# Loading turned one-hots and one-hots by single iterations in the three mask stages of a graph-network kernel

## The chip, the core and the metric

The kernel runs on one core of a Trainium2 chip. The metric is the device time of one execution in microseconds (us). An engine below is TensorE (PE), VectorE (DVE), ScalarE (ACT), GpSimd (POOL) or SyncE (SP); SP issues the plain transfers and POOL the gathers, and both kinds run on the core's 16 DMA engines.

## The reference

The model is four graph layers on 6250 nodes and 200,000 edges with 64 features. The third layer, three rounds of an attention over the edges, is where the change lies. One round, cut to what matters:

```
f1 = relu(x[row] @ nb_W[l] + nb_b[l])
f2 = relu(x[col] @ self_W[l] + self_b[l])
h = relu(concatenate([f1, f2], axis=1) @ att1_W[l] + att1_b[l])
log_alpha = (h @ att2_W[l] + att2_b[l])[:, 0]
mask = clip(sigmoid(log_alpha) * (ZETA - GAMMA) + GAMMA, 0.0, 1.0)
rowsum = segment_sum(mask, row, num_segments=n) + 1e-06
```

The products with the weights are taken over nodes before this stage. The stage itself adds the two node parts of each edge, takes the inner product with `att2_W`, makes the mask of each edge, and sums the masks by row.

## The kernel before

The edges stand sorted by row block (128 nodes) in 288 iterations (`IT`) of 7 chunks (`BATCH`) of 128 edges. Four iterations are a quad (`QUADS` = 72), three quads a round of 12 buffers. A chunk's one-hot matrix (edge by node of its block) and its turned form lie in DRAM as `hot_s` and `turned_s`; per partition an iteration has 1792 bytes of one-hots (bf16) and 896 bytes of turned ones (fp8).

`stage_masks` runs once in each of the three rounds (`l` = 0, 1, 2). Its engines work in loops of their own, ordered by semaphores:

- SP loads the turned one-hots (L1931) and the one-hots (L1935) a quad at a time, three quads of each deep. At the last iteration of quad q it waits until PE has used the turned ones of that quad (`part`) and loads those of quad q+3; then it waits until PE has collected quad q-3 (`summed`) and loads the one-hots of quad q.
- PE spreads the row part of an iteration to its edges with 21 matmuls (L2016) into one of four PSUM buffers, which ACT must have emptied (`laid`). After the last iteration of quad q it runs `collect` of quad q-3: 28 small matmuls (L2004) that sum the masks by node, for which it waits on the one-hots (`hot_came`) and on DVE's masks (`masked`).
- ACT copies an iteration's gather index (L1967) and the PSUM tile (L1970) into one of 12 `cols` buffers, stages the next row part, and once a quad takes the sigmoid.
- POOL gathers 128 rows of 1792 bytes from `cols_all` and adds them to what stands in `cols` (L1958).
- DVE makes the logits from the sum (L2049, L2054), and once a quad the masks (L2039 to L2041 and the split into bf16 parts).

`each12` writes a loop of 12 iterations per round with a head of `first` iterations and a tail written out.

Of the kernel before, what the change touches and what calls it, by code (L numbers as in the profile page):

```python
# [5 lines left out]
fp32 = mybir.dt.float32  # L6
# [30 lines left out]
IT = NBT  # L37
# [3 lines left out]
QUADS = IT // 4  # L41
# [85 lines left out]
def add_zeros(nc, m, sums, first):  # L127


    flat = sums.rearrange("p b f -> p (b f)")  # L130
    for c in range(0, flat.shape[1], 512):
        last = nc.tensor.matmul(flat[:, c:min(c + 512, flat.shape[1])], m.zeros_b[:, 0:P], m.zeros_b[:, 0:min(512, flat.shape[1] - c)],
                                start=first, stop=not first)
    return last


def block_of(table, block):

    return table[:, bass.ds(block, 1), :].rearrange("p a f -> p (a f)")
# [28 lines left out]
def as_words(hots):  # L168


    return hots.rearrange("p t n -> p (t n)").bitcast(fp32).rearrange("p (b w) -> p b w", b=1)
# [17 lines left out]
        step(it, it % 4, it // 4, it + 1 < IT, o)  # L189


def each12(eng, step, first=0, o=None, per=0):


    for it in range(first):
        step(it, it // 4 % 3, it % 4, it // 12, True, o)
    rounds = (IT - first - 2) // 12
    start = 0 if o is None else o.n
    with eng.Fori(0, rounds) as k:
        order = None if o is None else Order(eng, o.sem, per, k, start)  # L200
        for n in range(first, first + 12):
            step(k * 12 + n, n // 4 % 3, n % 4, k + n // 12, True, order)
        assert o is None or order.n == order.last, (order.n, order.last)
    if o is not None:
        o.n = start + rounds * per
    for it in range(first + rounds * 12, IT):
        step(it, it // 4 % 3, it % 4, it // 12, it + 1 < IT, o)


def look_ahead(it, n):  # L210

    return not isinstance(it, int) or it + n < IT
# [1208 lines left out]
def stage_conv_messages(nc, m, dst3, scale, acc):  # L1421
# [5 lines left out]
    with ctx:  # L1427
# [19 lines left out]
        with nc.Block() as block:  # L1447
            @block.sync
            def _(sp):
                def load_turned(it, i):  # L1450
                    sp.dma_start(as_words(turned[:, i, :, :]),
                                 m.turned_d[:, bass.ds(it, 1), :]).then_inc(turned_came[i], 16)

                def load(it, n):
                    sp.dma_start(v[:, n, :, :].rearrange("p (b c) w -> p b (c w)", c=C),
                                 m.rows_d[:, bass.ds(it, 1), 0:C * W]).then_inc(u_came[n], 16)

                def step(it, s, i, k, more, _):
                    if look_ahead(it, 12):
                        sp.wait_ge(spread, it + 9)  # L1460
                        load_turned(it + 12, i)
                    if look_ahead(it, 12):
                        sp.wait_ge(weighed, it + 3)
                        load(it + 12, s * 4 + i)
                for i in range(4):
                    load_turned(i, i)
                    load(i, i)
                for n in range(4, 12):
                    load(n, n)
                for x in range(4, 12):  # L1470
                    sp.wait_ge(spread, x - 3)
                    load_turned(x, x % 4)
                each12(sp, step)
# [44 lines left out]
            def _(act):  # L1518
# [49 lines left out]
                soften(0, 0)  # L1568
                close(4, 1)
                each12(act, step)  # L1570

            @block.vector
# [324 lines left out]
def stage_masks(nc, m, l, row_part3, mask, rowsum):  # L1897
# [5 lines left out]
    with ctx:  # L1903
        def sem(n):
            return ctx.sem(f"{name}_{n}")

        def sb(n, s, d=fp32):
            return ctx.enter_context(nc.sbuf_tensor(f"{name}_{n}", s, d))
        turned = sb("turned", [P, 3, 4, BATCH, P], fp8)
        onehot = sb("onehot", [P, 3, 4, BATCH, P], bf16)  # L1910
# [8 lines left out]
        first = sb("first", [P, 1])  # L1919
        part_ps = [ctx.enter_context(nc.psum_tensor(f"{name}_part_ps{j}", [P, 8, F], fp32))[:, 0:BATCH, :] for j in range(4)]  # L1920
        sums = ctx.enter_context(nc.psum_tensor(f"{name}_sums_ps", [P, 512], fp32))[:, 0:3 * NB].rearrange("p (b c) -> p b c", c=3)
        came, hot_came = [sem(f"came{s}") for s in range(3)], [sem(f"hot_came{s}") for s in range(3)]
        arrived = [sem(f"arrived{n}") for n in range(12)]
        indexed, part, laid, hid, logits, opened, masked, summed, order, gate = (sem(n) for n in (
            "indexed", "part", "laid", "hid", "logits", "opened", "masked", "summed", "order", "gate"))
        table = m.cols_all.rearrange("p n w -> (p n) w")
        with nc.Block() as block:
            @block.sync
            def _(sp):
                def load(quad, s):  # L1930
                    sp.dma_start(turned[:, s, :, :, :].rearrange("p i t n -> p (i t n)").bitcast(fp32).rearrange("p (b w) -> p b w", b=4),  # L1931
                                 m.turned_s[:, bass.ds(quad * 4, 4), :]).then_inc(came[s], 16)

                def load_hot(quad, s):
                    sp.dma_start(onehot[:, s, :, :, :].rearrange("p i t n -> p (i t n)").bitcast(fp32).rearrange("p (b w) -> p b w", b=4),  # L1935
                                 m.hot_s[:, bass.ds(quad * 4, 4), :]).then_inc(hot_came[s], 16)

                def step(it, s, i, k, more, _):
                    if i == 3 and look_ahead(it, 12):
                        sp.wait_ge(part, it + 1)  # L1940
                        load(k * 3 + s + 3, s)
                    if i == 3 and (not isinstance(it, int) or it > 11):
                        sp.wait_ge(summed, k * 3 + s - 2)
                        load_hot(k * 3 + s, s)
                for s in range(3):
                    load(s, s)
                for s in range(3):
                    load_hot(s, s)
                each12(sp, step, first=12)

            @block.gpsimd
            def _(pool):
                def step(it, s, i, k, more, _):
                    n = s * 4 + i
                    pool.wait_ge(indexed, it + 1)
                    pool.wait_ge(laid, it + 5)
                    pool.sem_inc(gate, 1)
                    nc.gpsimd.indirect_dma_start(cols[:, n, :], None, table, bass.IndirectOffsetOnAxis(index[:, n, :], 0),  # L1958
                                                 compute_op=ALU.add).then_inc(arrived[n], 16)
                each12(pool, step)  # L1960
# [31 lines left out]
            @block.tensor  # L1992
            def _(pe):
                quads = Blocks(nc, pe, m.table_s)
                add_zeros(nc, m, sums, True)

                def collect(quad, s, k):
                    pe.wait_ge(hot_came[s], k * 16 + 16)
                    pe.wait_ge(masked, quad + 1)
                    pe.sem_inc(gate, 1)  # L2000
                    for h in range(4):
                        blocks = quads.of(quad * 4 + h, h)
                        for t in range(BATCH):
                            last = nc.tensor.matmul(block_of(sums, blocks[0]), onehot[:, s, h, t, :], mask3[:, s, h * BATCH + t, :],  # L2004
                                                    start=False, stop=False)
                    last.then_inc(summed, 1)

                def step(it, s, i, k, more, _):
                    pe.wait_ge(staged, it + 1)
                    if i == 0:  # L2010
                        pe.wait_ge(came[s], k * 16 + 16)
                    pe.wait_ge(laid, it + 1)
                    pe.sem_inc(gate, 1)
                    for t in range(BATCH):
                        for n in range(3):
                            last = nc.tensor.matmul(part_ps[i][:, t, :], turned[:, s, i, t, :], now[:, i, n, :],  # L2016
                                                    start=n == 0, stop=n == 2)
                    last.then_inc(part, 1)
                    if i == 3 and (not isinstance(it, int) or it > 11):
                        collect(k * 3 + s - 3, s, k - 1)  # L2020
                each12(pe, step, first=12)
                for s in range(3):
                    collect(QUADS - 3 + s, s, KQ - 1)
                add_zeros(nc, m, sums, False).then_inc(summed, 1)
# [385 lines left out]
```

## Time and profile before

| what | value |
|---|---|
| time, median of 3 runs | 13434.62 us (13433.39 to 13440.18) |
| profiled execution, its own time | 13429.55 us |
| its span, first to last instruction | 13427.9 us |
| the three mask stages, first to last gather | 7404.1 to 7977.4, 9160.5 to 9733.2, 10919.0 to 11490.0 us |
| POOL busy in 400 us of the first mask stage | 318.0 us |
| PE, DVE, ACT busy in the same 400 us | 256.6, 309.7, 185.1 us |
| share of the 16 DMA engines, same 400 us | 1.09 |

The share of the DMA engines is the time that packets took, divided by 16 times the stretch. Packets of two queues overlap a little on one engine, so it can pass 1. Queue q0 is POOL's, q1 is SP's. In the list of issues the size is given as the profile counts it.

### The profile page before, as it was taken

Reading aid. Unit: us, or ns where it says so; the run is one execution under the profiler, and the core shown is the slowest. Engines: PE = TensorE matmul, PEld = TensorE weight load, DVE = VectorE, ACT = ScalarE, POOL = GpSimd, SP = SyncE. Lnnn points to the kernel's source line nnn. Section 1 sums busy time; section 2 is a strip of 40 time slices with the busy share of each in tenths; the row PEclk is TensorE's granted clock in tenths of the full one; section 3 lists DMA queues with packets and bytes.
Section 4 is the critical chain, followed back from the end, with each engine's and each line's share of the span. In section 5 each row is a group of like instructions: output and inputs, shape, how many; then the busy total and the mean of one; then the engine's idle time right before and its main releaser. Section 6 shows DMA issues by size and latency. Waiting matters only on the chain. (4 is left out here: it accounts for less than half of the span.)

```text
span 13427.9 us, 435110 instructions
## 1 busy us (share of the span) xinstructions
PE 8386.1 (62%) x149095; PEld 7781.2 (58%) x149106; DVE 8123.5 (60%) x16922; ACT 7153.5 (53%) x19126; POOL 4953.9 (37%) x4482
## 2 busy tenths in 40 slices
PE   6333333368865557995776656766667666666776
PEld 5333333358854447885666656666656566565765
DVE  5666666668889999981551762725717437256056
ACT  0111111158865558986106448975479764697510
POOL 2666666633310001110540751515705238143044
PEclk8555555579988889998559668587685686855965
DMA  5444442259977768987757999779987799976986
GB/s 191 144 146 137 140 144 80 74 179 344 344 242 201 202 188 284 323 280 269 250 170 284 286 263 335 256 250 306 281 324 258 220 328 289 309 270 189 403 284 190
DMA packets 1274842, 3241.39 MB, mean 241 GB/s; under 512 B 374794, under 2 KB 771652, under 8 KB 1263522
## 3 DMA queue, kind: packets, MB, share of 16 engines
q1 hardware_dynamic: 899278, 2289.91, 48.2%
q0 software_dynamic: 331264, 823.09, 23.9%
q10 hardware_dynamic: 44116, 125.96, 3.1%
q8 instruction: 113, 1.85, 0.1%
q14 instruction: 71, 0.58, 0.0%
HBM read 2042.53 MB, written 1129.76 MB: 236 GB/s over the span
## 5 line engine op out<-in xcount | busy, mean ns | idle before, releaser
L521 POOL DMA_INDIRECT rows_s<-place_rec,place_index x1568 | 1619.1, 1033 | 933.7 <-issue 534.5
L1958 POOL DMA_INDIRECT mask_cols<-cols_all,mask_index x864 | 1370.2, 1586 | 1329.1 <-ACT mask_index L1967 1127.5
L2119 ACT ACTIVATE hop_parts<-hop_x,mask 128x64 f32<-128x64 f32 x6048 | 1524.2, 335 | 6.5 <-issue 2.4
L2103 POOL DMA_INDIRECT hop_x<-cols_all,hop_index x864 | 824.4, 954 | 1632.0 <-ACT hop_index L2110 971.9
L596 PE MATMUL place_slot_ps<-place_runs,place_oh_turned 50*128 50x100 f32 x3136 | 733.6, 421 | 1103.9 <-DVE place_runs L635 785.1
L2159 PE MATMUL hop_sums_ps<-hop_parts,hop_onehot 128*128 128x64 bf16 x18144 | 1115.3, 240 | 467.3 <-DVE hop_parts L2138 392.0
L596 PEld LDWEIGHTS place_slot_ps<-place_runs,place_oh_turned 50*128 50x128 f32 x3136 | 686.6, 327 | 1136.9 <-issue 1136.6
L2159 PEld LDWEIGHTS hop_sums_ps<-hop_parts,hop_onehot 128*128 128x128 bf16 x18144 | 982.6, 129 | 602.3 <-issue 601.2
L2135 DVE TENSOR_TENSOR hop_parts<-hop_parts 128x448 f32<-128x448 f32 x864 | 540.3, 625 | 1201.5 <-ACT hop_parts L2119 1039.4
L2049 DVE SCALAR_TENSOR_TENSOR mask_hidden<-mask_cols,att 128x448 f32<-128x448 f32 x864 | 538.6, 623 | 1087.5 <-DMA mask_cols<-cols_all,mask_index 990.6
L550 ACT COPY place_pair_now<-place_pair 128x8 f32 x196 | 38.7, 197 | 1934.6 <-issue 1921.4
L2016 PE MATMUL mask_part_ps<-mask_now,mask_turned 128*128 128x64 bf16 x18144 | 916.4, 231 | 37.0 <-issue 22.2
L1970 ACT COPY mask_cols<-mask_part_ps 128x448 f32<-128x448 f32 x864 | 460.0, 532 | 865.3 <-PE mask_part_ps L2016 710.3
L2016 PEld LDWEIGHTS mask_part_ps<-mask_now,mask_turned 128*128 128x128 fp8e4 x18144 | 889.7, 124 | 44.4 <-issue 43.5
L1478 POOL DMA_DIRECT2D cm_onehot<-hot_d x288 | 152.1, 528 | 2027.9 <-POOLq L104 1230.0
L1687 PE MATMUL hop_in_rows_ps<-hop_in_now,hop_in_turned 128*128 128x64 bf16 x18144 | 574.1, 194 | 278.7 <-DMA hop_in_turned<-turned_d 137.7
L1687 PE MATMUL att_in_rows_ps<-att_in_now,att_in_turned 128*128 128x64 bf16 x18144 | 574.0, 194 | 256.8 <-DMA att_in_turned<-turned_d 108.5
L1687 PEld LDWEIGHTS hop_in_rows_ps<-hop_in_now,hop_in_turned 128*128 128x128 fp8e4 x18144 | 555.2, 99 | 297.8 <-issue 297.7
L1687 PEld LDWEIGHTS att_in_rows_ps<-att_in_now,att_in_turned 128*128 128x128 fp8e4 x18144 | 555.2, 99 | 276.2 <-issue 276.1
L2138 DVE TENSOR_TENSOR hop_parts<-hop_parts 128x448 f32<-128x448 f32 x864 | 544.1, 630 | 126.9
L2054 DVE TENSOR_REDUCE mask_logit<-mask_hidden 128x7 f32<-128x448 f32 x864 | 536.1, 621 | 128.5 <-issue 3.3
L2004 PE MATMUL mask_sums_ps<-mask_mask,mask_onehot 128*128 128x3 bf16 x6048 | 191.5, 166 | 660.4 <-DVE mask_mask L809 337.4
(391 smaller groups left out, 26197.8 us busy)
## 6 DMA issues: line engine op xcount, KB each, us to landing
cols_all<-att_in_rows SPq DMA_DIRECT2D x216, 896.0 KB
mask_onehot<-hot_s SPq DMA_DIRECT2D x216, 896.0 KB
cols_all<-hop_in_rows SPq DMA_DIRECT2D x216, 896.0 KB
hop_onehot<-hot_s SPq DMA_DIRECT2D x216, 896.0 KB
rows_all<-blank SPq DMA_DIRECT2D x72, 1808.0 KB
ct_u<-rows_all SPq DMA_DIRECT2D x288, 452.0 KB
cm_v<-rows_all SPq DMA_DIRECT2D x288, 448.0 KB, 3.7
cm_onehot<-hot_d POOLq DMA_DIRECT2D x288, 448.0 KB
```

What stands on the lines that cost most here:

```text
L521: nc.gpsimd.indirect_dma_start(m.rows_s.rearrange("p n w -> (p n) w"), bass.IndirectOffsetOnAxis(index[:, j, t:t + 1], 0), rec[:, j, t, :] ...
L596: last = nc.tensor.matmul(slot_ps[b][:, t, 0:2 * NBK], oh_turned[:, b, t, :], runs[:, b, t, :], start=True, stop=True)
L1687: last = nc.tensor.matmul(rows_ps[i][:, t, :], turned[:, s, i, t, :], now[:, i, n, :], start=n == 0, stop=n == 2)
L1958: nc.gpsimd.indirect_dma_start(cols[:, n, :], None, table, bass.IndirectOffsetOnAxis(index[:, n, :], 0), compute_op=ALU.add).then_inc(arri ...
L2016: last = nc.tensor.matmul(part_ps[i][:, t, :], turned[:, s, i, t, :], now[:, i, n, :], start=n == 0, stop=n == 2)
L2049: nc.vector.scalar_tensor_tensor(out=hidden[:, j, :, :], in0=cols[:, s * 4 + i, :].rearrange("p (c f) -> p c f", f=F), scalar=0.0, in1=b2( ...
L2054: nc.vector.tensor_reduce(logit[:, s, i * BATCH:(i + 1) * BATCH], hidden[:, j, :, :], AX.X, ALU.add).then_inc(logits, 1)
L2103: nc.gpsimd.indirect_dma_start(x[:, s * 4 + i, :, :].rearrange("p c f -> p (c f)"), None, table, bass.IndirectOffsetOnAxis(index[:, s * 4 ...
L2119: last = nc.scalar.activation(parts[:, i, 0, t * F:(t + 1) * F], x[:, s * 4 + i, t, :], ACT.Copy, scale=mask[:, bass.ds(it * BATCH + t, 1)])
L2135: nc.vector.tensor_tensor(rest, whole, upper(whole), ALU.subtract).then_inc(halved, 1)
L2138: nc.vector.tensor_tensor(last, rest, upper(rest), ALU.subtract).then_inc(parted, 1)
L2159: last = nc.tensor.matmul(block_of(sums, blocks[0]), onehot[:, s, i, t, :], upper(parts[:, i, q, t * F:(t + 1) * F]), start=False, stop=False)
```

## The change

The stage's loads are issued one iteration at a time: at iteration `it` SP waits until PE has used that iteration's turned one-hots and loads those of iteration `it + 12` into their place, then waits until quad q-4 is collected (q is the quad of `it`) and loads the one-hots of iteration `it - 4`. Each of the 12 buffers has its own semaphore, on which PE waits per iteration for the turned ones, and four times in `collect` for the one-hots. `each12` gets a parameter for the length of its written-out tail.

```diff
-def each12(eng, step, first=0, o=None, per=0):
+def each12(eng, step, first=0, o=None, per=0, ahead=2):
...
-    rounds = (IT - first - 2) // 12
+    rounds = (IT - first - ahead) // 12
...
-        came, hot_came = [sem(f"came{s}") for s in range(3)], [sem(f"hot_came{s}") for s in range(3)]
+        came, hot_came = [sem(f"came{n}") for n in range(12)], [sem(f"hot_came{n}") for n in range(12)]
...
-                def load(quad, s):
-                    sp.dma_start(turned[:, s, :, :, :].rearrange("p i t n -> p (i t n)").bitcast(fp32).rearrange("p (b w) -> p b w", b=4),
-                                 m.turned_s[:, bass.ds(quad * 4, 4), :]).then_inc(came[s], 16)
-
-                def load_hot(quad, s):
-                    sp.dma_start(onehot[:, s, :, :, :].rearrange("p i t n -> p (i t n)").bitcast(fp32).rearrange("p (b w) -> p b w", b=4),
-                                 m.hot_s[:, bass.ds(quad * 4, 4), :]).then_inc(hot_came[s], 16)
+                def load(it, s, i):
+                    sp.dma_start(as_words(turned[:, s, i, :, :]), m.turned_s[:, bass.ds(it, 1), :]).then_inc(came[s * 4 + i], 16)
+
+                def load_hot(it, s, i):
+                    sp.dma_start(as_words(onehot[:, s, i, :, :]), m.hot_s[:, bass.ds(it, 1), :]).then_inc(hot_came[s * 4 + i], 16)
 
                 def step(it, s, i, k, more, _):
-                    if i == 3 and look_ahead(it, 12):
+                    if look_ahead(it, 12):
                         sp.wait_ge(part, it + 1)
-                        load(k * 3 + s + 3, s)
-                    if i == 3 and (not isinstance(it, int) or it > 11):
-                        sp.wait_ge(summed, k * 3 + s - 2)
-                        load_hot(k * 3 + s, s)
-                for s in range(3):
-                    load(s, s)
-                for s in range(3):
-                    load_hot(s, s)
-                each12(sp, step, first=12)
+                        load(it + 12, s, i)
+                    if not isinstance(it, int) or it > 15:
+                        sp.wait_ge(summed, k * 3 + s - 3)
+                        load_hot(it - 4, (s - 1) % 3, i)
+                for n in range(12):
+                    load(n, n // 4, n % 4)
+                for n in range(12):
+                    load_hot(n, n // 4, n % 4)
+                each12(sp, step, first=16, ahead=13)
+                sp.wait_ge(summed, QUADS - 3)
+                for i in range(4):
+                    load_hot(IT - 4 + i, 2, i)
...
-                    pe.wait_ge(hot_came[s], k * 16 + 16)
+                    for h in range(4):
+                        pe.wait_ge(hot_came[s * 4 + h], k * 16 + 16)
...
-                    if i == 0:
-                        pe.wait_ge(came[s], k * 16 + 16)
+                    pe.wait_ge(came[s * 4 + i], k * 16 + 16)
```

On SP, the loads ahead of the loop and the loop's first quad stood like this before (the last number of a row is the words of 4 bytes per partition and iteration or quad):

```order
L1931 DMA mask_turned<-turned_s 128x896 x3
L1935 DMA mask_onehot<-hot_s 128x1792 x3
L1931 DMA mask_turned<-turned_s 128x896 x3
L199 UNCONDITIONAL_BRANCH
L199 ISA
L1931 ISA
L1931 DMA mask_turned<-turned_s 128x896
L1943 REGISTER_ALU
L1935 ISA
L1935 DMA mask_onehot<-hot_s 128x1792
```

And in the changed kernel, with the loop's first two iterations:

```order
L1931 DMA mask_turned<-turned_s 128x224 x12
L1934 DMA mask_onehot<-hot_s 128x448 x12
L1931 DMA mask_turned<-turned_s 128x224 x16
L199 UNCONDITIONAL_BRANCH
L199 ISA
L1931 ISA
L1931 DMA mask_turned<-turned_s 128x224
L1941 ISA
L1934 ISA
L1934 DMA mask_onehot<-hot_s 128x448
L1938 REGISTER_ALU
L1931 ISA
```

Each load is a quarter of what it was, there are four for one, and a turned load and a one-hot load now alternate at every iteration.

On PE, the place where a quad's last matmuls end and the collecting begins stood like this before:

```order
L2009 REGISTER_ALU
L2016 MATMUL mask_part_ps<-mask_now,mask_turned 128x64 x21
L1998 ISA
L1999 ISA
L121 ISA
L121 TENSOR_LOAD table_s
L2004 ISA
L2004 MATMUL mask_sums_ps<-mask_mask,mask_onehot 128x3 x7
```

And in the changed kernel:

```order
L2011 REGISTER_ALU
L2017 MATMUL mask_part_ps<-mask_now,mask_turned 128x64 x21
L2000 ISA
L2001 ISA
L121 ISA
L121 TENSOR_LOAD table_s
L2006 ISA
L2006 MATMUL mask_sums_ps<-mask_mask,mask_onehot 128x3 x7
```

The rows are the same ones: the added waits are attached to instructions that stood there before, and PE's order of work has not moved.

## Rows read from the trace of the kernel before

**Rows 1.** The page's slices: mean busy share of the DMA engines, in tenths

```profile
DMA  5444442259977768987757999779987799976986
```

**Rows 2.** Stretches: us, busy us of PE, PEld, DVE, ACT, POOL, clock, DMA share, GB/s

```profile
7500.00:7900.00 400.00, 256.59 (x5643) 248.89 (x5644) 309.70 (x758) 185.05 (x654) 317.96 (x202) 0.68 1.09 289
...
11020.00:11420.00 400.00, 253.61 (x5617) 245.51 (x5614) 310.44 (x760) 185.38 (x657) 320.41 (x203) 0.69 1.09 290
...
5500.00:5900.00 400.00, 364.55 (x4375) 346.48 (x4375) 400.00 (x626) 379.40 (x344) 65.99 (x125) 1.00 0.97 322
...
3300.00:3700.00 400.00, 341.44 (x5781) 324.39 (x5779) 324.10 (x945) 355.71 (x591) 129.19 (x119) 1.00 0.98 344
```

**Rows 3.** DMA view, mask stage, 7500 to 7900: packets, MB, share; issues

```profile
q0 software_dynamic: 29110, 46.38, 65.3%
q1 hardware_dynamic: 14500, 69.32, 44.1%
...
mask_onehot<-hot_s SPq DMA_DIRECT2D x51, 896.0 KB
mask_turned<-turned_s SPq DMA_DIRECT2D x51, 448.0 KB
mask_cols<-cols_all,mask_index POOLq DMA_INDIRECT x202
```

**Rows 4.** Waits, 7500 to 7900: who waited for whom, us, times, longest

```profile
PE mask_sums_ps L2004 <- DVE mask_mask L809: 86.3, 33, 3.3
PE mask_sums_ps L2004 <- issue: 54.5, 18, 3.7
...
POOL mask_cols L1958 <- issue: 43.3, 142, 0.3
POOL mask_cols L1958 <- ACT mask_index L1967: 36.7, 54, 1.7
DVE mask_hidden L2049 <- DMA mask_cols<-cols_all,mask_index: 26.0, 48, 1.0
```

**Rows 5.** POOL's gathers of each mask stage: ns min/median/max, first and last start

```profile
L1958 POOL DMA_INDIRECT mask_cols<-cols_all,mask_index x288: 1530/1539/1999, 7404.1 to 7977.4; - x144
...
L1958 POOL DMA_INDIRECT mask_cols<-cols_all,mask_index x288: 1530/1539/1996, 9160.5 to 9733.2; - x144
...
L1958 POOL DMA_INDIRECT mask_cols<-cols_all,mask_index x288: 1530/1539/1995, 10919.0 to 11490.0; - x144
```

**Rows 6.** DMA view, convolution messages, 5500 to 5900

```profile
q1 hardware_dynamic: 36000, 71.70, 48.0%
...
cm_v<-rows_all SPq DMA_DIRECT2D x125, 448.0 KB, 3.7
cm_turned<-turned_d SPq DMA_DIRECT2D x125, 112.0 KB
```

**Rows 7.** DMA view, convolution statistics, 3300 to 3700

```profile
q1 hardware_dynamic: 68006, 82.96, 64.1%
...
hot_s<-cs_onehot SPq DMA_DIRECT2D x119, 224.0 KB
e_turned<-cs_e_turned SPq DMA_DIRECT2D x118, 224.0 KB
cs_rec<-rows_s SPq DMA_DIRECT2D x118, 126.0 KB
turned_s<-cs_turned SPq DMA_DIRECT2D x118, 112.0 KB
```

**Rows 8.** DMA view, a spread stage with q1 alone, 6200 to 6300

```profile
q1 hardware_dynamic: 7921, 37.74, 100.9%
```

**Rows 9.** Timeline: SP's loads of one quad, PE's first matmul of a stage

```profile
7602.06 0.33 SPq L1931 DMA_DIRECT2D mask_turned<-turned_s  x1
7605.84 0.33 SPq L1935 DMA_DIRECT2D mask_onehot<-hot_s  x1
...
7401.31 0.80 PE L2016 MATMUL mask_part_ps<-mask_now,mask_turned 128*128 128x64 bf16 x12 [3.22 <-DMA mask_turned<-turned_s]
```

## The prediction

> **What bounds the kernel now.** The slices of the page come first: where the mask stages lie (7404 to 7977, 9160 to 9733, 10919 to 11490 us, [rows 5]) the DMA row stands at 9 [rows 1]. Next the busy times inside a stage: in 400 us POOL works 318, DVE 310, PE 257 and ACT 185, while the DMA engines stand at 1.09, with 289 GB/s [rows 2]; the third stage reads the same. No engine is full, so the reader has to ask whether the DMA engines are, or whether a ring of waits is.
>
> A pace for each: 202 gathers start in 400 us [rows 3], 1.98 us per iteration or 7.92 us per quad. POOL alone could go at 1.54 us per gather [rows 5] plus the 0.30 that it pauses between two (43.3/142, [rows 4]): 1.84, or 7.36 per quad. The 0.56 that is left per quad is mostly POOL's wait for ACT: 36.7 us in 54 waits, 0.68 each (in place of a pause of 0.30), one per quad [rows 4]. ACT waits there for PE, and PE for the masks, 86.3 + 54.5 = 140.8 us ahead of 51 collects, 2.76 us each [rows 4]; the masks wait for the sums that the gathers bring. So there is a ring, and a gather's flight through the DMA engines is part of it.
>
> What decides how long a flight takes is whether the engines have room. A stage that does nothing but plain loads and stores moves 37.74 MB in 100 us at a share of 1.01 [rows 8]: 377 GB/s is what the engines do when full. In the mask stage SP's queue moves 69.32 MB and POOL's 46.38 MB in 400 us [rows 3]. But each gather adds to what stands in `cols`, so it must read that as well: counted twice, 46.38 MB become 92.76, and 162 MB in 400 us are 405 GB/s. That is already above the full rate. I therefore take the DMA engines as the bound of the mask stages, and the ring's waits as the place where it shows. If that holds, smoothing the loads cannot help, and only the work that the loads give the engines counts.
>
> **The change part by part.** *Bytes*: none are added or taken away; 1792 + 896 per partition and iteration go in either way.
>
> *Packets.* A packet is one partition's row: 102 loads of 128 rows with 16 semaphore writes each are 14,688, and the queue shows 14,500 [rows 3]. After the change a quad has 8 loads for 2: 1024 rows for 256, and 128 semaphore writes for 32. That is 864 more packets per quad. What a packet costs beyond its bytes no row shows by itself, but SP's queue can be read at two mixes and solved for (ns per packet, ns per byte). In the mask stage 0.441 x 16 x 400 = 2822 us go to 14,500 packets and 69.32 MB [rows 3]. In the convolution's messages, with rows of 896 and 3584 bytes, 0.480 x 6400 = 3072 us go to 36,000 packets and 71.70 MB [rows 6]: together 7.3 ns per packet. In the convolution's statistics, with rows of 896, 1008 and 1792 bytes, 0.641 x 6400 = 4102 us go to 68,006 packets and 82.96 MB [rows 7]: with the mask stage 14.3 ns. The plain stage [rows 8] with [rows 6] gives 0.2 ns, the lower end, but its loads and stores are another mix. I take 10 ns, between the first two: the first has loads from DRAM into SBUF of just 896 bytes, as here; the second has the 1792 bytes, but mostly stores. Per quad that is 864 x 10 / 16 = 540 ns per DMA engine, and as packets overlap by the share of 1.09, 495 ns of time. Over 72 x 3 = 216 quads: **+107 us**. At 7.3 ns it is +78, at 14.3 ns +153, at 0.2 ns +2.
>
> *Order of the loads.* Before, a turned load and 3.8 us later a one-hot load come per quad [rows 9]; now they come one by one. In a full engine the order changes who waits, not how much is moved: I cost it at nothing as long as PE doesn't run dry. Turned ones are asked for 12 iterations ahead (before, 9 for a quad's first). The one-hots of quad q were asked for 12 iterations ahead of their collect (at the end of quad q, used at the end of q+3); now they are asked for between 11 and 8 ahead. 8 x 1.98 = 15.8 us still covers the 3.7 us that a load in another full stage takes to land [rows 6].
>
> *SP.* Eight issues per quad at 0.33 us [rows 9] are 2.7 us of 7.92, so SP keeps up. Its wait for `summed` now asks for quad q-4, which PE collected before the quad of `it` began, so the turned load behind it is no longer held by a collect, as it was. At a stage's head SP issues 24 loads in place of 6, some 8 us, beside the first gathers.
>
> *PE.* Three more waits per quad on turned ones, and three more in collect; none adds an instruction, as the order shows. Nothing shows the price of one. Even at the 0.30 us that POOL pauses between two instructions [rows 4], 6 x 0.30 = 1.8 us is covered by the 2.76 us that PE idles ahead of a collect; without that cover it would be 1.8 x 216 = 389 us at most. I take nothing.
>
> *The stage's head.* PE's first matmul waits 3.22 us for the first turned load of 448 KB [rows 9]; a quarter of it should land sooner, worth between 0 and 3.2 us, three times: 0 to 10 us. The DMA engines start at the same moment and are full at once, so I take 0.
>
> The sum: 13429.55 (profiled execution) + 107 = 13536.6. The median of the runs is 5.07 above that execution, so I forecast **13,540 us**.
>
> **The rivals.**
>
> *Faster: the ring binds, not the engines.* For it: a share near 1 alone proves little, since the messages stage shows 0.97 while DVE is busy in all 400 us and is plainly its bound [rows 2]; and DVE does wait 26.0 us per 400 for gathers [rows 4], which share the engines with one-hot rows of 7168 bytes, four times their own. With rows of 1792 and 896 bytes the gathers land sooner, PE gets its masks sooner, and POOL's waits on ACT go. It decides where the DMA engines have room for all their work within POOL's 7.36 us per quad. Its price: 0.56 us x 216 = 121 us, and up to 10 us at the heads: down to 13,305. Against it: the 405 GB/s, and a share that stays above 1. The Trainium skill's page "DMA: Bandwidth & Descriptors" (Queues, rings and completion order) says that a DMA engine goes round its queues packet by packet; by that rule the gathers do gain a larger turn beside small rows, but it moves waiting from POOL's queue to SP's and makes no room. Chance 0.15.
>
> *No change that can be measured.* Packets cost nothing beyond their bytes (the 0.2 ns end, +2 us), or about half of the ring's gain meets the packets' cost: 13,410 to 13,460. Chance 0.14.
>
> *Slower by more: the shorter lead of the one-hots, or a price per load.* If gathers take their turns first and SP's queue runs behind, a one-hot asked for 8 iterations ahead comes late, and PE waits at `hot_came` with the next quad's matmuls behind it, ACT and POOL behind those. One more microsecond per quad is 216 us: 13,650. Likewise if each of the six added loads of a quad cost its 0.33 us issue in series: 2.0 x 216 = 428, or 13,860. Against both: the 8 iterations are four times the landing time shown, and the statistics stage passes 474 loads and stores of 112 to 224 KB in 400 us, 0.84 us apart, closer than the 0.99 us here [rows 7]. The same page (Rules for kernel authors) tells one to coalesce small transfers, and its fit in the section on one DMA's anatomy has about 2.0 us fixed for each; in series that would be 6 x 2.0 x 216 = 2592 us, which is an estimate from that page. The 0.84 us spacing of [rows 7] shows that fixed times overlap, so the row decides. Chance 0.09.
>
> **How the numbers follow.** The forecast, slower by the packets' cost (13,461 to 13,620), has 0.62. A difference of about 0.2%, 27 us, is what a measurement of this kernel can tell from none. Slower by more than that: 0.62 + 0.09 = 0.71; within: 0.14; faster: 0.15. The range starts at 13,405, which takes in the "no change" case, and ends at 13,650, which takes the 14.3 ns end (13,588) with half as much again (13,664) nearly whole, and the smaller form of the last rival. Outside lie nearly all of the faster case and half of the last: just under 0.2.
>
> **What would show it.** If I am right, the DMA share of a mask stage stays at 1.05 or more, POOL's gathers of 400 us fall from 202 to about 190 (8.4 us per quad), SP's queue shows about 54,000 packets per 400 us at an equal share or more for fewer bytes, and the three stages grow by some 36 us each from first to last gather while nothing else moves. POOL's wait on ACT per quad grows from 0.68 to about 1.2 us, and PE may now wait on `hot_came` or on turned ones. If the ring was the bound, the stages shrink, POOL starts 210 or more gathers in 400 us, its waits on ACT go, and the DMA share falls. A stage that grows while the DMA share falls below 1 would speak for a late one-hot or SP.

## The result and the profile after

The changed kernel takes 13528.72 us (median of 8 runs) against 13434.39 us for the kernel before (8 runs): +94.3 us, ratio 1.0066, interval 1.0055 to 1.0077. The forecast was 13,540 us, slower by 105.

The page of the changed kernel: slices of the DMA engines, and SP's queue (packets, MB, share).

```profile
DMA  5444442259977769978748999779987699976986
...
q1 hardware_dynamic: 1085902, 2289.99, 48.9%
```

The slices of the mask stages stand at 9 as before [rows 1]. SP's queue has 186,624 packets more than the 899,278 of the page before, which is 864 for each of 216 quads, and practically the same bytes.

The stretches of the first and the third mask stage, columns as in [rows 2]:

```profile
7500.00:7900.00 400.00, 248.10 (x5425) 239.55 (x5423) 295.69 (x718) 179.07 (x629) 303.55 (x193) 0.67 1.12 275
...
11090.00:11490.00 400.00, 242.31 (x5376) 234.31 (x5376) 295.62 (x720) 177.86 (x627) 307.89 (x193) 0.67 1.12 275
```

Every engine is less busy than before, the DMA share has gone from 1.09 to 1.12, and the rate from 289 to 275 GB/s. The DMA view of the first of them, as in [rows 3]:

```profile
q0 software_dynamic: 27613, 43.99, 61.1%
q1 hardware_dynamic: 55390, 66.20, 50.5%
...
mask_onehot<-hot_s SPq DMA_DIRECT2D x193, 224.0 KB
mask_turned<-turned_s SPq DMA_DIRECT2D x192, 112.0 KB
mask_cols<-cols_all,mask_index POOLq DMA_INDIRECT x193
```

193 gathers start in 400 us where it was 202: 8.29 us per quad for 7.92. Four times as many packets of SP carry a little less, and take 50.5% of the engines for 44.1%. POOL's gathers over each stage, as in [rows 5]:

```profile
L1959 POOL DMA_INDIRECT mask_cols<-cols_all,mask_index x288: 1531/1540/1998, 7410.2 to 8017.1; - x144
...
L1959 POOL DMA_INDIRECT mask_cols<-cols_all,mask_index x288: 1531/1540/1977, 9198.4 to 9800.7; - x144
...
L1959 POOL DMA_INDIRECT mask_cols<-cols_all,mask_index x288: 1531/1540/1992, 10980.2 to 11585.1; - x144
```

The stages last 606.9, 602.3 and 604.9 us from first to last gather; before they lasted 573.3, 572.7 and 571.0. That is +97.1 us together, against +88.7 between the spans of the two profiled executions (13516.6 and 13427.9): the whole loss lies in the mask stages, and the rest moved by less than 10 us.

Who waits there, 7500 to 7900, as in [rows 4]:

```profile
PE mask_sums_ps L2006 <- issue: 106.9, 35, 5.2
POOL mask_cols L1959 <- ACT mask_index L1968: 51.5, 51, 2.5
DVE mask_hidden L2050 <- DMA mask_cols<-cols_all,mask_index: 42.6, 75, 1.3
POOL mask_cols L1959 <- issue: 41.2, 135, 0.3
PE mask_sums_ps L2006 <- DMA mask_onehot<-hot_s: 41.0, 13, 4.8
```

PE no longer waits for DVE's masks ahead of a collect; it waits for one-hots (41.0 us, and 106.9 for which the trace names nothing). POOL's wait per quad has grown from 0.68 to 1.01 us. SP's own waits in the same stretch of the kernel before:

```profile
SPq L1931 <- PE mask_part_ps L2016: 170.2, 49, 4.1
SPq L1935 <- PE mask_sums_ps L2004: 164.3, 51, 4.8
```

and of the changed kernel, where this is the only row:

```profile
SPq L1931 <- PE mask_part_ps L2017: 5.0, 7, 1.5
```

SP's issues in the changed kernel (ns, shortest, median and longest, of turned ones and of one-hots):

```profile
L1931 SPq DMA_DIRECT2D mask_turned<-turned_s x192: 5/750/2722, 7500.8 to 7898.2; - x192
```

```profile
L1934 SPq DMA_DIRECT2D mask_onehot<-hot_s x193: 3/472/1461, 7499.6 to 7899.0; - x193
```

SP used to wait for PE during 334 of 400 us and issue a load in 0.33 us. Now it hardly waits for PE; it is held at the issue itself, up to 2.7 us, for a reason that the trace doesn't name. The reading here is that SP's loads don't get away, that there is a queue of them, and that PE runs into its end; the experiments with half the one-hots and with pairs bear on it.

### The profile page after: what moved, and what is told of

It is laid out like the page before. It is cut to its first block and busy times, and to the rows that moved or that the text cites. A ratio compares the mean times of both kernels' runs of the same rounds, so it can differ in the third digit from the quotient of the medians.

```text
span 13516.6 us, 440264 instructions
## 1 busy us (share of the span) xinstructions
PE 8396.5 (62%) x149095; PEld 7786.0 (58%) x149106; DVE 8129.0 (60%) x16922; ACT 7152.2 (53%) x19126; POOL 4967.0 (37%) x4482
```

## The experiments

There are two theories. **A**: the DMA engines are full, and the loss is the price of the added packets. **B**: the one-hots are asked for 8 to 11 iterations ahead in place of 12, and come late. A third, a price per load (SP's issue, semaphore writes, PE's waits on it), was the other half of the last rival. To it belongs a limit of SP's: SP could be held because it can't put out more loads or packets, and not because the DMA engines are full. The experiments ran on other chips, on which the kernel before takes 13,302 to 13,313 us, so each is compared with the kernel before on its own chip.

| kernel | added packets per quad | us against before | ratio, interval |
|---|---|---|---|
| turned ones alone by iterations | 432 | +43.6 | 1.0035, 1.0021 to 1.0048 |
| one-hots alone by iterations | 432 | +35.3 | 1.0028, 1.0018 to 1.0038 |
| quarters, old moments | 864 | +74.3 | 1.0061, 1.0047 to 1.0075 |
| whole quads, one-hots late | 0 | +8.0 | 1.0006, 0.9997 to 1.0015 |
| before, half the one-hots | 0 | -77.9 | 0.9941, 0.9928 to 0.9954 |
| after, half the one-hots | 576 | -55.5 | 0.9964, 0.9952 to 0.9976 |
| pairs, spread | 288 | +48.7 | 1.0036, 1.0023 to 1.0049 |
| pairs, old moments | 288 | +45.1 | 1.0034, 1.0021 to 1.0048 |
| one-hots in halves of an iteration | 1440 | +117.6 | 1.0090, 1.0077 to 1.0103 |
| the changed kernel again | 864 | +82.1 | 1.0061, 1.0048 to 1.0075 |
| two loads per quad, cut rows | 768 | +77.5 | 1.0059, 1.0045 to 1.0072 |

**The two parts alone.** The first kernel has the new loads of turned ones beside the old loads of one-hots, the second the reverse; PE's waits follow.

```diff
+                    if look_ahead(it, 12):
+                        sp.wait_ge(part, it + 1)
+                        load(it + 12, s, i)
                     if i == 3 and (not isinstance(it, int) or it > 11):
                         sp.wait_ge(summed, k * 3 + s - 2)
                         load_hot(k * 3 + s, s)
```

> The turned one-hots alone are loaded by single iterations, the one-hots by quads at the moments of the kernel before. Theory A (full DMA engines, the price is per packet): of the 864 added packets per quad this kernel adds 432 (384 rows, 48 semaphore writes), half, so half of the measured +94 us: about 13,481 us. Theory B (the one-hots are asked for 8 to 11 iterations ahead in place of 12 and come late): the one-hots' lead is as before, so no change: 13,434.

> The one-hots alone are loaded by single iterations, four iterations behind, the turned ones by quads. Theory A: the other half of the added packets, about 13,481 us. Theory B: the whole loss, about 13,528.

They lose 43.6 and 35.3 us: both parts cost, the turned ones, whose lead only grew, no less than the one-hots. Their sum, 78.9, is near the changed kernel's 82.1. Theory B gives nothing for the first and so can't be the whole cause.

**Order and lead apart from cutting.** The third kernel issues the four loads of a quad together at the moments of the kernel before; the fourth keeps whole quads and asks for the one-hots a quad later.

```diff
+                        for h in range(4):
+                            load(it + 9 + h, s, h)
...
-                        sp.wait_ge(summed, k * 3 + s - 2)
-                        load_hot(k * 3 + s, s)
+                        sp.wait_ge(summed, k * 3 + s - 3)
+                        load_hot(k * 3 + s - 1, (s - 1) % 3)
```

> All loads are cut into single iterations as in the changed kernel, but the four of a quad are issued together at the moments at which the kernel before issued the quad, the one-hots with their old lead of 12 iterations. Theory A: all 864 added packets, the whole loss, about 13,528 us. Theory B: no change, 13,434.

> Whole quads as in the kernel before, but the one-hots of a quad are asked for four iterations later, 8 ahead of their use, at the last moment at which the changed kernel asks for its own. Theory A: no packet is added, 13,434 us within 27. Theory B: the whole loss, about 13,528 or more, and PE shows waits for the one-hots.

The cutting with the old order and the old lead costs +74.3 us; the short lead with whole loads costs 8.0, which the interval doesn't tell from none. Ahead of a collect PE waits in the late kernel, over 400 us of its first mask stage, for the same things as before:

```profile
PE mask_sums_ps L2006 <- DVE mask_mask L809: 80.1, 27, 5.3
PE mask_sums_ps L2006 <- issue: 65.1, 24, 4.9
```

No row of it names the one-hots. B is out: for whole loads, eight iterations are lead enough.

**The packets alone.** This kernel has two loads per quad, with the old moments, semaphores and waits. Its buffers have 128 bytes of space after each iteration, so a load moves four short rows per partition.

```diff
-        turned = sb("turned", [P, 3, 4, BATCH, P], fp8)
-        onehot = sb("onehot", [P, 3, 4, BATCH, P], bf16)
+        turned_w, onehot_w = sb("turned", [P, 3, 4, C * P // 4 + 32]), sb("onehot", [P, 3, 4, C * P // 2 + 32])
...
+                    sp.dma_start(turned_w[:, s, :, 0:C * P // 4], m.turned_s[:, bass.ds(quad * 4, 4), :]).then_inc(came[s], 16)
...
+                    sp.dma_start(onehot_w[:, s, :, 0:C * P // 2], m.hot_s[:, bass.ds(quad * 4, 4), :]).then_inc(hot_came[s], 16)
```

> The kernel before with its two loads per quad, its moments, semaphores and waits, but the buffers have 128 bytes of space after each iteration, so that a load moves four rows of 1792 or 896 bytes per partition in place of one of 7168 or 3584: 768 of the 864 added packets and nothing else. Theory A (the price is per packet): 768/864 of the changed kernel's loss, about +0.55%. If the price is per load (its issue on SP, its 16 semaphore writes, the waits on it): no change.

> The changed kernel once more, on the chip of the next two, so that they can be set against it. About +0.66% against the kernel before.

The kernel with cut rows loses 77.5 us, the changed kernel on the same chip 82.1. The DMA view of the former over 400 us of the first mask stage:

```profile
q0 software_dynamic: 27566, 43.91, 60.9%
q1 hardware_dynamic: 50784, 66.15, 49.8%
...
mask_onehot<-hot_s SPq DMA_DIRECT2D x49, 896.0 KB
mask_turned<-turned_s SPq DMA_DIRECT2D x48, 448.0 KB
mask_cols<-cols_all,mask_index POOLq DMA_INDIRECT x192
```

and its waits ahead of PE's matmuls:

```profile
PE mask_sums_ps L2003 <- DMA mask_onehot<-hot_s: 69.7, 33, 3.4
...
PE mask_part_ps L2015 <- DMA mask_turned<-turned_s: 20.7, 16, 2.1
```

The loads are as large and as few as before, SP's queue has 50,784 packets where the changed kernel has 55,390 and takes nearly the same share (49.8 and 50.5%), the gathers go at the same pace (192 for 193), and PE waits for one-hots though they are asked for 12 iterations ahead. Number and size of the rows are the cause; the number of loads, PE's added waits, order and lead leave under 5 us between the two, inside both intervals. The space in the buffers wasn't run alone, but the quarters have none and lose as much (+74.3). SP's issues are not told apart by this kernel, since SP is held at them here too, longer for each load (ns, in the same 400 us):

```profile
L1932 SPq DMA_DIRECT2D mask_turned<-turned_s x48: 730/4994/6043, 7394.1 to 7787.1; - x48
L1935 SPq DMA_DIRECT2D mask_onehot<-hot_s x49: 1206/2694/6821, 7388.9 to 7790.0; - x49
```

**Room in the engines.** Both kernels were run with the one-hots of only two iterations of each quad loaded beyond the first three quads.

```diff
-                def load_hot(quad, s):
-                    sp.dma_start(onehot[:, s, :, :, :].rearrange("p i t n -> p (i t n)").bitcast(fp32).rearrange("p (b w) -> p b w", b=4),
+                def load_hot(quad, s, n=2):
+                    sp.dma_start(onehot[:, s, 0:n, :, :].rearrange("p i t n -> p (i t n)").bitcast(fp32).rearrange("p (b w) -> p b w", b=n),
...
-                    if not isinstance(it, int) or it > 15:
+                    if i < 2 and (not isinstance(it, int) or it > 15):
```

> The kernel before, but beyond the first three quads only the one-hots of a quad's first two iterations are loaded (the others keep old values, so the masks' sums by node are not the reference's). This takes 0.9 MB x 1/2 per quad off the DMA engines. Theory A: a full engine's work falls by about 8 x 140 ns = 1.1 us per quad, below POOL's 7.36, so the stage goes at POOL's pace: up to 0.56 us x 216 = 121 us less, about 13,315 to 13,345 us, and the DMA share falls towards 1. If the engines are not the bound, little moves: above 13,400.

> The changed kernel, loading only the one-hots of a quad's first two iterations beyond the first twelve iterations (the masks' sums by node are not the reference's). The bytes are those of the half-loading form of the kernel before. Theory A: with room in the engines the packets cost little: 13,315 to 13,365 us, within 30 of that form. Theory B, or a price in PE's and SP's added waits: the loss stays, 94 above that form, about 13,420.

Taking bytes away from the kernel before, and nothing else, gives 77.9 us back, less than the 89 to 119 that were expected (13,434 less 13,345 and 13,315). Its stretch of 400 us in the first mask stage, and its waits:

```profile
7400.10:7800.10 400.00, 261.69 (x5894) 253.26 (x5895) 314.68 (x786) 194.57 (x678) 335.91 (x211) 0.69 1.05 241
```

```profile
POOL mask_cols L1958 <- issue: 53.3, 175, 0.3
POOL mask_cols L1958 <- ACT mask_cols L1970: 5.8, 19, 0.3
POOL mask_cols L1958 <- ACT mask_index L1967: 5.2, 17, 0.3
```

POOL's wait for ACT has gone (36.7 to 5.2 us) and it gathers back to back: 211 in 400 us, 1.90 us each, of which 1.59 (335.91/211) is work. POOL is the bound now, yet the DMA share reads 1.05. The changed kernel with the same bytes is 22.4 us slower than that (-55.5 for -77.9). As it issues six loads per quad for two, only 576 packets are added; in full engines 432 cost 35 to 44 us and 864 cost 74 to 82. Its stretch, its waits, and its issues of turned ones:

```profile
7385.60:7785.60 400.00, 262.70 (x5796) 253.26 (x5792) 311.90 (x772) 192.10 (x675) 336.89 (x208) 0.70 1.08 237
```

```profile
POOL mask_cols L1959 <- issue: 55.8, 183, 0.3
POOL mask_cols L1959 <- ACT mask_cols L1971: 5.5, 18, 0.3
POOL mask_cols L1959 <- ACT mask_index L1968: 2.1, 7, 0.3
```

```profile
L1931 SPq DMA_DIRECT2D mask_turned<-turned_s x208: 5/333/690, 7386.7 to 7783.8; - x104
```

POOL waits no more in it than in the other, so much of the price is hidden once the engines have room. In this stretch a gather keeps POOL 1.62 us (336.89/208) in place of 1.59; why, and whether that is all of the 22.4 us, is not shown. SP's issue is back at a median of 0.33 us, though the loads are as small as in the changed kernel: SP is held where the engines are full.

**More and fewer packets.** The changed kernel was run with loads of two iterations, spread or together at the old moments, and with each one-hot load cut in two.

```diff
-                    sp.dma_start(as_words(onehot[:, s, i, :, :]), m.hot_s[:, bass.ds(it, 1), :]).then_inc(hot_came[s * 4 + i], 16)
+                    words = as_words(onehot[:, s, i, :, :])
+                    for at in (slice(0, 224), slice(224, 448)):
+                        sp.dma_start(words[:, :, at], m.hot_s[:, bass.ds(it, 1), at]).then_inc(hot_came[s * 4 + i], 16)
```

> The changed kernel with loads of two iterations at a time. Theory A: 256 added rows and 32 semaphore writes per quad against the kernel before, a third of 864, so a third of +94: about 13,465 us. Theory B: the lead of the one-hots is 8 to 10 iterations, hardly other than in the changed kernel: about 13,528.

> Loads of two iterations, but both of a quad issued together at the moments of the kernel before, with the old lead. The spread pairs measured +0.36% where a fixed price per packet gives +0.22%. If issuing them one by one has a price of its own, this kernel falls to +0.22% or lower; if the price per packet is simply higher for the first ones, it stays at +0.36%.

> The changed kernel with each one-hot load cut once more, into two of 896 bytes per partition. Theory A: 512 rows and 64 semaphore writes more per quad than the changed kernel, 576/864 of +94 = +63 on top of it: about 13,590 us. Theory B: the moments of asking are the same, so about 13,528.

The pairs lose 48.7 and 45.1 us where a third of the loss was expected (31), and the halves 117.6 where 94 + 63 was. The moments of issue make no difference (48.7 and 45.1). The loss rises with the packets, but not in proportion: 45 to 49 us for 288, 35 to 44 for the 432 of the two parts (no more, by the intervals), 74 to 82 for 864, 118 for 1440.

These kernels also bear on SP's issues. In the pairs issued together SP waits for PE in 400 us of the first mask stage, and is not held at its issues:

```profile
SPq L1935 <- PE mask_sums_ps L2007: 138.0, 48, 4.4
SPq L1931 <- PE mask_part_ps L2019: 132.0, 44, 3.6
```

PE waits there for masks ahead of a collect, and no row names the one-hots:

```profile
PE mask_sums_ps L2007 <- DVE mask_mask L809: 139.5, 47, 4.0
```

So 45.1 us are lost with SP mostly waiting for PE and without a named wait for a one-hot. In the halves SP's queue passes half as many packets again as in the changed kernel (55,390), with 12 loads per quad:

```profile
q1 hardware_dynamic: 81423, 64.89, 50.9%
...
mask_onehot<-hot_s SPq DMA_DIRECT2D x378, 112.0 KB
mask_turned<-turned_s SPq DMA_DIRECT2D x189, 112.0 KB
```

SP can thus put out more loads and more packets than the changed kernel asks of it, so a fixed limit of SP's on either isn't what holds it there.

That the loss isn't in proportion shows in SP's packet time too: spread pairs over 400 us of the first mask stage,

```profile
q1 hardware_dynamic: 28201, 67.43, 46.8%
```

with 196 gathers, 8.16 us per quad, give 0.468 x 8.16 = 3.82 us of SP's packets per quad and engine, 0.33 more than the 0.441 x 7.92 = 3.49 before, 18 ns for each of 288/16 packets. The changed kernel gives 0.505 x 8.29 = 4.19, 13 ns for each of 864/16, and the halves (188 gathers, 8.51 us) 0.509 x 8.51 = 4.33, 9 ns for each of 1440/16. The traces are of different chips: the late kernel, which adds no packet, reads 0.445 x 7.96 = 3.54, so 3 of the 18 ns may be the chip's.

One-hots in fp8 would have half the bytes too. That wasn't tried on the chip.

## Why the prediction was right or wrong

Two rows that the text below reads are these. The first is SP's queue in the kernel before, in a stage of plain loads and stores from 12,420 to 12,760 us:

```profile
q1 hardware_dynamic: 25768, 136.78, 100.9%
```

The second is PE's first matmul of the first mask stage in the changed kernel:

```profile
7407.48 5.76 PE L2017 MATMUL mask_part_ps<-mask_now,mask_turned 128*128 128x64 bf16 x125 [1.84 <-DMA mask_turned<-turned_s]
```

- *What bounds the kernel.* Right: the mask stages hang on the DMA engines' work, as the half-loaded kernel shows, since 77.9 us come back when only bytes go. The prediction was also right not to rest on the share: that run shows 1.05 where POOL is the bound. Two of its readings were off. The first is the 377 GB/s, which is not the most that full engines move: the stage above moves 136.78 MB in 340 us, 402 GB/s. So 405 GB/s, with the row that a gather adds to counted, is at the full rate and not above it. That a gather counts twice was argued, and packet time agrees: 0.653 x 6400 us for 202 x 128 rows are 162 ns for a gather's row of 1792 bytes, where the halves' rows of 896 bytes take 0.509 x 6400 / (567 x 128) = 45 ns. The second is POOL's own pace, which was taken from the median gather. By the mean, 317.96/202 = 1.57 us [rows 2], it is 7.50 us per quad, so that 0.42 us x 216 = 91 us were to be won, not 121.
- *Packets.* The count of 864 per quad is exact, on the page too. The price was 10 ns, taken between 7.3 and 14.3; the recorded time is 13 ns per added packet. The sum of +107 us came out as +94.3, so this term was 13% too large: 0.495 us per quad forecast, 0.44 measured (94.3/216; the counts of gathers, 8.29 - 7.92, give 0.37). The step that was off is turning engine time into elapsed time: SP's recorded packet time per quad grew by 0.69 us per engine, that of the gathers fell by 0.10 (0.653 x 7.92 to 0.611 x 8.29), and the two overlap more than before (share 1.12 for 1.09), so that about 0.4 is left. Price and overlap were both off, in opposite directions, and that 13,540 came so near 13,529 is partly luck. The prediction also treated the price as constant, and by the recorded time it falls as packets are added.
- *Order and lead.* Right in the time: neither costs anything that can be measured (late one-hots 8.0 us, pairs spread or together 48.7 and 45.1). That lead covers the landing was wrong as a picture: PE waits for one-hots in the kernels that load them all and add 432 packets or more (69.7 us with cut rows and the old lead, 41.0 in the changed kernel). With the pairs it waits for masks, and time is lost all the same, so which transfer is late doesn't tell the cause.
- *SP and PE.* "SP keeps up" was wrong: SP is held at its issues, up to 2.7 us each, and hardly waits for PE. This goes with the loss without being its source: the pairs lose 45.1 us while SP mostly waits for PE, and the halves pass more packets. How much it adds where SP is held isn't shown. PE's added waits cost nothing that can be measured, as forecast: the kernel with cut rows has none of them and is as slow.
- *The head.* Costed at nothing, with up to 10 us as a bound. In the first stage PE's first matmul waits 1.84 us for its turned ones where it waited 3.22 [rows 9], and the first gather reaches DVE 5.7 us after its start (7410.2 to 7415.9), where it took 9.0 (7404.1 to 7413.1): a small gain inside the bound, which the page's totals can't tell apart from the rest.
- *The faster rival.* Its first half holds in part: at the head the first gather lands sooner, and PE's wait for masks has gone. But the waiting only moved, as argued against it: 86.3 us for masks became waits for one-hots, DVE waits longer for gathers than before (42.6 us for 26.0), and the engines had no room to give. The rule cited beside it, from the Trainium skill's page "DMA: Bandwidth & Descriptors" (Queues, rings and completion order), has an engine go round its queues packet by packet, where a packet is a group of descriptors and not the single row that this profile calls one. That PE's named wait went from the masks behind POOL's gathers to SP's one-hots (0 to 41.0 us) agrees with it; the pairs, where it stays with the masks, don't show the move.
- *The bigger loss.* A price per load is excluded by the kernel with cut rows, the shorter lead by the late one. The fixed 2.0 us cited there from the Trainium skill ("DMA: Bandwidth & Descriptors", Anatomy of one DMA) is a fit for DMAs issued from GpSimd, and these loads are SP's. Six added loads per quad cost 0.44 us in all here, so nothing near six times 2.0 us is paid in series.

## What to carry to other kernels

Before loads are cut finer to smooth them, ask whether the DMA engines have room: count bytes against the fastest stage that does nothing but copy, and count a gather that adds twice. Where they were full here, order and lead made no difference, and the number of rows did: 768 more rows per quad at equal bytes, in the same two loads, cost 0.59%. And when a full resource is served in another order, the waits in the profile change their names; only the pace of the stage says what it cost.

## What the runs showed of the hardware that was not expected

- The DMA share of a stretch can read 1.05 while POOL sets the pace and 77.9 us have been won by taking bytes away.
- A packet's price is not constant: 18 ns of recorded time for each of 288 added per quad, 13 ns for 864, 9 ns for 1440. Why is open.
- Four short rows cost about the same whether they are four loads or one: +82.1 and +77.5 us on one chip.
- SP's issue of a load, 0.33 us in the kernel before, takes a median of 0.75 us for turned ones and up to 2.7 in the changed kernel, and a median of 5.0 us with cut rows; with half the one-hots, and so room in the engines, small loads are back at 0.33.
- With pairs issued together the changed loads cost 45.1 us though no wait of PE names a one-hot: the time is lost in other waits than those for the loads that were changed.
